# Tail one-hots of a unit built by one VectorE instruction, and the order of VectorE's, TensorE's and ScalarE's work inside a relation

## What was changed

The six tail one-hots of a unit become one tensor_tensor over 6 x 210 columns, with both operands spread; the seven units built during the H groups keep the six instructions. In P2 unit 1's products move from behind portion 4 to behind portion 2 and unit 2's from behind portion 9 to behind portion 7. VectorE gets an order of its own, DVE_STEPS, in which each of the five one-hot builds stands behind a step. ScalarE evicts unit 1 before the four t_high copies, and unit 2 before the next weights' first two parts.

```diff
-P2 = [("a", 0), ("h", 0), None, ("h", 1), ("a", 1), None, ("h", 2), None, ("h", 3), ("a", 2), ("h", 4), None,
+P2 = [("a", 0), ("h", 0), ("a", 1), ("h", 1), None, None, ("h", 2), ("a", 2), ("h", 3), None, ("h", 4), None,
       ("a", 3), ("h", 5), None, ("h", 6), ("a", 4), None, ("h", 7), None]
+DVE_STEPS = [("h", 0), ("a", 0), ("h", 1), ("a", 1), ("h", 2), ("h", 3), ("a", 2), ("h", 4), ("h", 5), ("a", 3),
+             ("h", 6), ("h", 7), ("a", 4)]
...
                     unit(0)
                     late_bias(rnd, k, odd)
                     late_high(rnd, k, odd, 0)
+                    unit(1)
                     for j in range(4):
                         t_high(rnd, k, odd, j)
-                    unit(1)
                     late_high(rnd, k, odd, 1)
+                    unit(2)
                     next_w((0, 1))
-                    unit(2)
                     next_w((2, 3))
...
-            def one_hots(U, u_local, par):
+            def one_hots(U, u_local, par, one_by_one=False):
...
-                for j in range(T):
-                    c = u_local * T + j
-                    last = v.tensor_scalar(oht[:, par, j, :], iota1[:, 0:TW], edges[:, 1, ds(c, 1)], None,
+                if one_by_one:
+                    for j in range(T):
+                        c = u_local * T + j
+                        last = v.tensor_scalar(oht[:, par, j, :], iota1[:, 0:TW], edges[:, 1, ds(c, 1)], None,
+                                               ALU.is_equal)
+                else:
+                    last = v.tensor_tensor(oht[:, par, :, :], iota1[:, 0:TW].unsqueeze(1).to_broadcast([P, T, TW]),
+                                           edges[:, 1, ds(u_local * T, T)].unsqueeze(2).to_broadcast([P, T, TW]),
                                            ALU.is_equal)
...
-                        one_hots(rnd * UPR + HOT_AT[n], HOT_AT[n], HOT_AT[n] % 2)
+                        one_hots(rnd * UPR + HOT_AT[n], HOT_AT[n], HOT_AT[n] % 2, one_by_one=True)
...
-                    for what, j in filter(None, P2):
+                    for what, j in DVE_STEPS:
```

## What the kernel has to compute

```python
# N = 625 nodes, D = 512, R = 8 relations, E = 20625 edges
h_self = x @ W_self.T + b_self
H_all = jnp.einsum('rod,nd->rno', W_rel, x) + b_rel[:, None, :]      # 16 products of (625, 512) by (512, 512)
msg_to_heads = H_all[rel, tails]
msg_to_tails = H_all[rel + R, heads]
agg = segment_sum(msg_to_heads, heads, N) + segment_sum(msg_to_tails, tails, N)
out = layernorm(x + relu(h_self + agg))
```

## Baseline

| | before |
|---|---|
| median of 3 runs | 440.88 us |
| profiled execution, its own time | 440.94 us |
| its span in the trace | 439.2 us |
| TensorE matmul (PE) busy | 428.7 us, 98% |
| VectorE (DVE) busy | 323.8 us, 74% |
| ScalarE (ACT) busy | 212.0 us, 48% |
| GpSimd (POOL) busy | 225.7 us, 51% |
| mean granted TensorE clock | 0.998 |

### Profiler output for the unedited kernel

How to read it: one execution, slowest core, us unless ns; L and a number is a source line. 1 busy time by engine, 2 the same in 40 slices (tenths; PEclk the granted TensorE clock), 3 DMA queues, 4 the chain that set the end, 5 groups by cost and what they waited for, 6 DMA issues and landing times.

```text
span 439.2 us, 8773 instructions
## 1 busy us (share of the span) xinstructions
PE 428.7 (98%) x2510; PEld 238.9 (54%) x2510; DVE 323.8 (74%) x706; ACT 212.0 (48%) x453; POOL 225.7 (51%) x209
## 2 busy tenths in 40 slices
PE   8999999999999999998999999999999999999995
PEld 5445554555455455545665665565565566566544
DVE  4998889888989997787847766676774776765144
ACT  5477767776776557133523522432352352153433
POOL 5147667666762003925539726744852973675200
PEclk9999999999999999999999999999999999999999
DMA  8844232233123327213302322312031141921011
GB/s 277 290 73 110 96 123 39 107 98 121 47 100 104 119 46 154 33 28 64 107 17 45 120 31 39 110 30 51 17 112 29 41 126 17 157 30 31 15 46 73
DMA packets 38037, 35.96 MB, mean 82 GB/s; under 512 B 30335, under 2 KB 30716, under 8 KB 35950
## 3 DMA queue, kind: packets, MB, share of 16 engines
q1 hardware_dynamic: 32942, 30.66, 27.9%
q10 hardware_dynamic: 2592, 4.72, 3.6%
q0 software_dynamic: 2464, 0.11, 0.5%
HBM read 27.54 MB, written 1.38 MB: 66 GB/s over the span
## 4 chain that ended last, share of the span: by engine, by line
PE 87%; DVE 9%; issue 2%; DVEq 1%; ACT 1%
PE bank L1175 30%; PE bank L1335 28%; PE bank L1311 13%; DVE oh L1022 7%; PE bank L1359 5%; PE bank L1216 5%; PE bank L1196 2%; PE bank L1239 2%; PE bank L1247 1%; PE bank L1185 1%; DVE t L959 1%; PE bank L1203 1%; DVE oh L1017 1%; DVE acc L940 0%; ACT acc L670 0%
## 5 line engine op out<-in xcount | busy, mean ns | idle before, releaser
L1335 PE MATMUL bank<-Hb 128*128 (+1 forms) x700 | 164.7, 379 | 0.0
L1175 PE MATMUL bank<-whl,XT 128*128 128x512 f16 x600 | 141.7, 378 | 0.0
L1335 PEld LDWEIGHTS bank<-Hb 128*128 128x128 f16 x700 | 68.2, 98 | 65.2
L1022 DVE TENSOR_SCALAR oh<-iota,edges 128x210 f16<-128x210 f16 x240 | 99.1, 481 | 0.0
L565 POOL DMA_INDIRECT table<-code_i,table_at x76 | 75.7, 996 | 43.7 <-issue 43.7
L1175 PEld LDWEIGHTS bank<-whl,XT 128*128 128x128 f16 x600 | 56.5, 97 | 55.5
L491 POOL TENSOR_TENSOR Hb<-t,Hb 128x512 f32 (+1 forms) x30 | 34.7, 1156 | 94.1 <-ACT Hb L684 94.1
L684 ACT ACTIVATE Hb<-t 128x512 f32 (+1 forms) x30 | 18.9, 630 | 114.4 <-DVE t L959 59.5
L1017 DVE TENSOR_TENSOR oh<-iota,edges 128x768 f16<-128x768 f16 x40 | 48.8, 1219 | 29.1 <-PE bank L1216 29.1
L497 POOL TENSOR_TENSOR whl<-wf,whl 128x512 f16<-128x512 f32 x28 | 36.3, 1318 | 35.0 <-ACT whl L661 34.8
L1080 DVE TENSOR_TENSOR Hb<-bank,Hb 128x512 f16<-128x512 f32 x50 | 34.5, 691 | 14.6 <-ACT Hb L756 14.4
(11 more groups left out here) (112 smaller groups left out, 450.9 us busy)
## 6 DMA issues: line engine op xcount, KB each, us to landing
wf<-in_w_dram SPq DMA_DIRECT2D x16, 1024.0 KB
bias<-in_b_dram ACTq DMA_DIRECT2D x17, 256.0 KB, 3.3
table<-code_i,table_at POOLq DMA_INDIRECT x76
wf<-in_w_dram SPq DMA_DIRECT2D x2, 512.0 KB, 7.1
acc<-in_xt_dram SPq DMA_DIRECT2D x1, 1024.0 KB, 5.7
Hb<-in_x_dram SPq DMA_DIRECT2D x1, 1024.0 KB
out_dram<-Hb SPq DMA_DIRECT2D x4, 256.0 KB
Hb<-in_xt_dram SPq DMA_DIRECT2D x3, 320.0 KB, 5.0
```

The costliest lines, as they stand in the source:

```text
L1022: last = v.tensor_scalar(oht[:, par, j, :], iota1[:, 0:TW], edges[:, 1, ds(c, 1)], None, ALU.is_equal)
L1175: last = nc.tensor.matmul(dest[:, :], XT[:, k, xh, m * P:(m + 1) * P], whl[:, wslot, wh, k * D:(k + 1) * D], start=(k, xh, wh) == mm[0] an ...
L1335: last = nc.tensor.matmul(bank[nb][:, :], lhs[:, kb, nb * P:(nb + 1) * P], Hb[:, ds(slots[d], 1), kb, hl, :].rearrange("p a d -> p (a d)") ...
```

## Timing with the edit

The kernel now needs 1.2% less time.

The changed kernel takes 435.34 us (median of 4 runs, 435.05 to 435.44) against 440.81 us (440.31 to 440.9): a ratio of 0.9877, 95% interval 0.986 to 0.9894, so 5.5 us faster.

What follows compares the result with a forecast made beforehand. The prediction took TensorE to bound the kernel and its six waits at step 1, 3.7 us, to go: 440.9 - 3.7 = 437.2 us, range 436.0 to 439.4, with nothing added for the single tail instruction.

Steps and rivals of the forecast that it cites:

- the sign: Whole kernel: faster by over 0.2% with chance 0.85, within 0.2% with 0.09, slower with 0.06.
- TensorE bounds the kernel: TensorE busy 428.7 of 439.2 us; where the change acts, idle only at step 1, 3.7 us over six relations.
- The cause is order: VectorE builds unit 2's one-hots (1.00 and 4.35 us) before copying step 0; TensorE stands 0.49 us; copying first ends all six waits.
- The single instruction takes 1.5 us: Tail one-hots, 1,260 columns: 1.5 us estimated from 0.95 us for 768; VectorE has slack, so nothing added to the sum.
- A wider instruction: GpSimd beside VectorE's wider instruction: may be held up by a microsecond, off the path.
- What is moved forward is ready: One-hots for portions moved earlier: unit 2's ready by about 311.5, five microseconds early; no new wait of size.
- Sum: 3.7 us: Whole kernel: all six step 1 waits go, 440.9 - 3.7 = 437.2 us; perhaps 0.1 us each of slower restart besides.
- the copy of step 2 behind unit 3's one-hots: Way to lose: VectorE's take_step 2 stands behind unit 3's one-hots; TensorE waits about 1 us in each of six relations.
- The strongest way to a slower time: TensorE waits about 1 us more in each of six relations; 443 us with a second such wait; slower had chance 0.06.
- late low parts: Later t_high copies and GpSimd, held up by the 1.5 us instruction, bring low parts late for step 3; about 1 us each relation.

## Review

### Why the kernel got faster, and where the prediction held

The main cause of the 5.5 us is that the six tail one-hots of a unit are one instruction, which beside a busy GpSimd takes 2.4 to 2.5 us where six took 3.0 to 4.35. TensorE makes a late H matrix in eight steps a relation, 0 to 7, and waits for VectorE's copy of the step before; the builds stand ahead of these copies. Alone, with every order left as it was, it gave 2.7 us (437.59 against 440.32 us), and it is what makes the new order usable: VectorE's new order alone, with six instructions, cost 13.9 us (454.18), and all the moves with six instructions cost 12.3 us (452.63). Single instruction and order together took 435.8 us, and the moves of two portions and of ScalarE's evictions brought it to 435.34, a difference at the edge of what was measured. From the start of the first step in relation 1 to that of the last in relation 6, the profiled executions took 217.6 us before, 213.8 with the single instruction alone, 213.2 with VectorE's order as well, and 212.4 after the whole change. So of 5.2 us there 3.8 belong to the single instruction. The order's own share, behind it, is 0.7 us: it ended relation 1's wait of 2.0 us, where GpSimd is idle beside the build, and brought late starts of step 3 in two relations (1.5 us). The medians put 1.8 us between these two kernels, with 1.2 us of scatter among the executions of the first.

The forecast had the sign right partly by luck: VectorE's order, which it took for the cause, costs 13.9 us with the six instructions, and the single instruction, which it priced at nothing, carried the gain.

- *TensorE bounds the kernel and idles where step 1 waits for VectorE's copy of step 0.* Right for step 1: of the waits for VectorE inside the relations, 3.7 us, none is left. That it idles only there was wrong: the waits list of before has 0.3 us of "issue" at the same matmul, which the prediction passed over, and step 3 started late in four relations.
- *The cause is order: the copy stands behind the one-hots.* This step failed. The copy was late because the build ahead of it was long. Shortened to one instruction in the same place, it let five of the six waits go; only relation 1's, where GpSimd was idle, needed the new order. Moved behind the copy as six instructions, it made the next copy late and cost 12.6 us of waits with all the moves and 13.2 us with VectorE's order alone.
- *The single instruction takes 1.5 us, against 1.19 for six alone and 4.35 beside GpSimd, and adds nothing to the sum, as VectorE has slack.* The 1.5 us is right beside an idle GpSimd (1.46). That the length adds nothing was wrong: beside a busy GpSimd it is 2.54 us for 4.35, and that carries more of the gain than anything else. VectorE's busy share of 74% is an average; at steps 1 to 3 it had none to spare: before, the copy of step 2 ended at 281.90 and TensorE started step 3 at 282.18, 0.3 us late.
- *A wider instruction holds GpSimd up by a microsecond, off the path.* Right: its subtractions went from 1,156 to 1,634 ns on average, single ones by up to 1.3 us, and TensorE waited for none of them.
- *What is moved forward is ready.* Right but for one small place: relation 1's unit 1, where step 1 started 0.37 us late and TensorE waited 0.2 us for ScalarE's eviction. Step 3 was 0.4 us late over all relations, by the copy of step 2.
- *Sum: 3.7 us.* The term was mis-sized, which is why the time lies outside the range: what was won in the relations is 5.2 us. The term took the recorded waits alone. The late starts at step 1 were 4.7 us by the distances between steps, some 0.17 us more for each wait (the prediction named 0.1 us and left it out of the sum), and step 3's late starts, 1.22 us in four relations, were missed: the waits list has them as 0.3 us of "issue". The prediction had the copy of step 2 behind unit 3's one-hots only as a way to lose; it was already happening.
- *The strongest way to a slower time: late low parts, or the copy of step 2 behind unit 3's one-hots, 1 us in each of six relations, and 443 us with a second such wait.* It did not come, and its sum is off: 437.2 us and six times 1 us is 443.2 us with one such wait, and 449 with two. A wait of this kind came with six instructions in the new order: the copy of step 1 stood behind unit 2's one-hots, TensorE waited up to 2.5 us for it in each relation, and the kernel took 452.63 us.

What makes six short instructions long is shown by cutting the single one into six of the same kind: 470.07 us, 7.66 us for six where one took 2.5. By the Trainium skill, SBUF — State Buffer, "Who interferes with whom", a VectorE instruction in a 2-port mode, or one with two SBUF inputs beside a GpSimd instruction that reads SBUF, contends with GpSimd for a shared pair of ports, and one blocks the other for the whole instruction. The traces agree: the single instruction took 1.46 us beside an idle GpSimd and 1.0 to 1.1 us more beside a busy one, about one GpSimd instruction (1.1 to 1.3 us). Six took 1.19 or 1.80 us beside an idle one, and 5.7 or 5.9 us more beside an unbroken row of GpSimd instructions, of which five began meanwhile. In which mode the six of the kernel before ran is not shown by any run.

### What to carry to other kernels

Beside a busy GpSimd, count VectorE's instructions before its columns: each one may wait for a whole GpSimd instruction, so one wide instruction was cheaper there (2.5 us for 4.35) even though it is slower alone (1.46 us for 1.19). Before work is moved behind a deadline, price it by what runs beside its new place, not its old one. For a saturated engine, compare distances between like steps over iterations and over runs; they find late starts that the list of waits does not have. The shortest in one trace is the floor only if one iteration is free of the wait: here before's shortest at step 1 was 5.21 us, and 4.75 came to light once the wait was gone.

### What the runs showed of the hardware

- Six tensor_scalar of 210 columns took 1.19 us beside an idle GpSimd and, by how much GpSimd had to do beside them, 3.0, 3.9, 4.35 and 6.85 us beside a busy one; six tensor_tensor 1.80 and 7.66 us; one tensor_tensor of 1,260 columns 1.46 and 2.4 to 2.5 us.
- The trade goes both ways: with six short instructions the GpSimd subtractions kept to 1.15 to 1.4 us, and in the changed kernel some took 2.1 to 2.4 us. Which GpSimd instruction pays depends on the order: with the single instruction alone, VectorE's order as before, all thirty subtractions kept to 1.16 us, and a row of four GpSimd instructions right behind one of them took 6.44 us where it had taken 5.22.
- A wait of 2.4 us on TensorE may be followed by a stretch at the lower clock: 0.51 granted, four matmuls in 1.91 us that elsewhere took 1.02. Behind another wait of that length the clock stayed at 1.00.
